# First attention of a transformer step on one Trainium2 core: sixteen products of ones ahead of the first turned scores, and every score and turned score product issued twice

## The chip, the cores and the metric

The kernel runs on one core of a Trainium2 chip, alone. A core has five engines that run their own instruction streams and meet at semaphores: TensorE (PE, matrix products into the PSUM banks), VectorE (DVE), ScalarE (ACT), GpSimd (POOL) and SyncE (SP), whose stream here only issues DMA copies. The metric is the device time of one execution in microseconds, the median over runs.

## The reference: what is computed

Eight batches of 128 rows by 512 columns pass four attention layers and four feed-forward layers, each behind a layer norm, each added to the residual. The change lies in the first attention. There the residual `x` (batch, 128 channels, 512 positions) is cut into 32 patches of 128 positions. Queries and keys come from the normed `x`, values from the context, with 8 heads of 8 channels each:

```python
scores = jnp.einsum('bhdi,bhdj->bhij', qh, kh) / jnp.sqrt(dh)
scores = jnp.where(mp[:, :, None, :] > 0, scores, -1e9)
attn = jax.nn.softmax(scores, axis=-1)
o = jnp.einsum('bhij,bhdj->bhdi', attn, vh).reshape(BN, DK, W)
o = gelu(o)
out = jnp.einsum('de,bew->bdw', Wo, o) + bo[:, None]
x = x + out * masks
```

## The kernel before: groups, steps and queues

**Tiling.** The work of the first attention is split into G0 = 16 groups: group g is batch g // 2 and one half of the eight heads (four heads). A group has four steps p = 0 to 3, one per patch of 128 positions. Step n = 4g + p makes a bank of 128 by 512 scores: 128 queries by four heads of 128 keys.

**Both ways round.** Each step makes its scores twice. `scores0` (line 1950) makes them with queries on the partitions, and VectorE takes the maximum of each row (line 1551). After the four steps of a group the maxima are split in two halves (`mhl`, lines 1558 and 1559), turned by TensorE (`turned_max0`, line 1979) and spread into blocks `mB` by VectorE (line 1566). `turned_scores0` makes the scores with keys on the partitions (line 1959) and adds the negated maxima by a second product into the same bank (line 1961, which waits for `mB`). ScalarE takes the exponential of that bank (line 1250, `probsT`), and `outputs0` (line 1971) multiplies by the values. `turned_outputs0` (line 1986) turns the outputs, and VectorE divides them by the sums.

**What a score product reads.** A product takes four heads at once. For that the keys (or queries) of a group stand in a block layout, `k0b` (or `q0b`), that SP's queue fills by four copies each (`blocks0`, line 910) once ScalarE has written `q0` and `k0`. For group g + 2 SP waits for the evicted queries and for the last turned product of group g (`a0_st`), issues the four copies of q, and only then the four of k. The scores of a group wait for the copies of k. The trace calls the buffers by shared names: `ring_l<-k` is the copy into `k0b`, `ring_h<-q` the one into `q0b`, `ring_l,q` the operands of a score product, `ring_h,k` those of a turned one.

**The order on TensorE** is written out by hand, for g from -1 to 15 and p from 0 to 3: the query products of group g + 2 (at p = 0, lines 1920 and 1921), the turned scores of step (g, p), the scores of step (g + 1, p), the turned outputs of group g - 1 (p = 0), the outputs of step (g, p - 1), the key products of group g + 2 (p = 1, lines 1928 to 1930), the values (p = 2, even g, lines 1936 and 1939) or the projection of a later batch (p = 2, odd g, lines 423 to 428 and 1912); after the four steps the outputs of step (g, 3) and the turning of the maxima of group g + 1. Banks 0 and 1 hold scores, 2 and 3 turned scores. From its third step on, a score product waits for the maximum taken two steps before (`a0_mx`) and a turned one for the exponential two steps before (`a0_e`).

**VectorE** runs, beside the maxima, a search for the largest entries of each context column that a later layer needs (lines 1519 and 1525): two pieces of it after each of the first three steps of a group, one while the maxima are turned.

A product in the kernel is a load of the weights and a product proper, two instructions in the trace (PEld and PE). `ones_r` is a tile of 128 by 512 ones of the same type as the operands; before the change single rows of it are used, to add a bias.

Of the kernel before, what the change touches and what calls it, by code (L numbers as in the profile page):

```python
# [21 lines left out]
P = 128  # L22
# [175 lines left out]
def program(nc, d, out):  # L198

    with ExitStack() as ctx:  # L200
# [3 lines left out]
        def sb(name, shape, dt=F32, where=ctx):  # L204
            return where.enter_context(nc.sbuf_tensor(name, shape, dt))
# [4 lines left out]
        bank = [ctx.enter_context(nc.psum_tensor(f"bank{i}", [P, 512], F32)) for i in range(8)]  # L210
# [15 lines left out]
        ones_r = sb("ones_r", [P, 512], F32R)  # L226
# [24 lines left out]
        k0 = sb("k0", [P, 3, D], F32R, e0)  # L251
# [31 lines left out]
        q0 = sb("q0", [P, 2, D], F32R, ea)  # L283
# [95 lines left out]
        q0b = ring_h[:, 0:8, :].rearrange("r (a p) (h j) -> r a p h j", a=2, h=4)  # L379
        k0b = ring_l[:, 0:8, :].rearrange("r (a p) (h j) -> r a p h j", a=2, h=4)  # L380
# [1515 lines left out]
        def _(t):  # L1896
# [8 lines left out]
            def projection0(b):  # L1905

                t.wait_ge(a0_c, b + 1)
                if b >= 1:
                    t.wait_ge(a0_ev, at0(2 * b - 1, "k"))
                c = slice(W0QK, W0QK + P)  # L1910
                mm3(bank[6][:], w0h[:, c], w0l[:, c], xnh[:, b % 2, :], xnl[:, b % 2, :], True, False)
                nc.tensor.matmul(bank[6][:], biasr[:, 0:P], ones_r[0:2, :], start=False, stop=True).then_inc(a0_pj, 1)

            def queries0(g):

                b, s = g // 2, g % 2
                t.wait_ge(a0_lo, b + 1)
                if g >= 1:
                    t.wait_ge(a0_ev, at0(g - 1, "q" if s == 0 else "v"))
                nc.tensor.matmul(bank[7][:], rep[:, 2 * s, :], qkh[:, :], start=True, stop=False)  # L1920
                nc.tensor.matmul(bank[7][:], rep[:, 2 * s + 1, :], qkl[:, :], start=False, stop=True).then_inc(a0_rp, 1)

            def keys0(g):

                b, s = g // 2, g % 2
                if s:
                    t.wait_ge(a0_ev, at0(g - 1, "k"))
                nc.tensor.matmul(bank[6][:], rep[:, 4 + 2 * s, :], qkh[:, :], start=True, stop=False)
                nc.tensor.matmul(bank[6][:], rep[:, 5 + 2 * s, :], qkl[:, :], start=False, stop=False)
                nc.tensor.matmul(bank[6][:], place[:, b, :], maskr[:, :], start=False, stop=True).then_inc(a0_rp, 1)  # L1930

            def values0(b):

                t.wait_ge(a0_ev, at0(2 * b, "q"))
                t.wait_ge(s_ctx[b % 2], 16 * (b // 2 + 1))
                nc.tensor.matmul(bank[7][:, 0:256].rearrange("j (p e) -> j p e", p=4), ones_r[0:2, 0:P],
                                 biasr[:, B0V:B0V + 64].unsqueeze(1).to_broadcast((2, 4, 64)), start=True, stop=False)
                for q in range(4):
                    ins = nc.tensor.matmul(bank[7][:, q * 64:(q + 1) * 64], ctx_n[:, b % 2, q * P:(q + 1) * P], w0v[:, :],
                                           start=False, stop=q == 3)  # L1940
                ins.then_inc(a0_rp, 1)

            def scores0(g, p):

                n, c = 4 * g + p, slice(p * P, (p + 1) * P)
                if p == 0:
                    t.wait_ge(s_k0b[g % 2], 64 * (g // 2 + 1))
                if n >= 2:
                    t.wait_ge(a0_mx, n - 1)
                nc.tensor.matmul(bank[n % 2][:], q0[:, g % 2, c], k0b[:, g % 2, p, :, :], start=True, stop=True).then_inc(a0_s, 1)  # L1950

            def turned_scores0(g, p):

                n, c = 4 * g + p, slice(p * P, (p + 1) * P)
                if p == 0:
                    t.wait_ge(s_q0b[g % 2], 64 * (g // 2 + 1))
                if n >= 2:
                    t.wait_ge(a0_e, n - 1)
                nc.tensor.matmul(bank[2 + n % 2][:], k0[:, g % 3, c], q0b[:, g % 2, p, :, :], start=True, stop=False)  # L1959
                t.wait_ge(a0_mb, g + 1)  # L1960
                nc.tensor.matmul(bank[2 + n % 2][:].rearrange("j (h i) -> j h i", h=4), pick4[:, p, :], mB[:, g % 2, :, :],  # L1961
                                 start=False, stop=True).then_inc(a0_st, 1)

            def outputs0(g, p):

                n = 4 * g + p
                t.wait_ge(a0_e, n + 1)
                if p == 0 and g >= 2:
                    t.wait_ge(a0_po, g - 1)
                for h in range(4):  # L1970
                    ins = nc.tensor.matmul(bank[4 + g % 2][32 * h:32 * h + 32, p * P:(p + 1) * P],
                                           v0[:, g // 2 % 2, p, 4 * (g % 2) + h, :], probsT[:, n % 3, h * P:(h + 1) * P],
                                           start=True, stop=True, tile_position=(0, 32 * h))
                ins.then_inc(a0_pv, 1)

            def turned_max0(g):

                t.wait_ge(a0_ml, g + 1)
                nc.tensor.transpose(bank[1][0:32, 0:P], mhl[:, :], ident[:, :]).then_inc(a0_mt, 1)

            def turned_outputs0(g):

                t.wait_ge(a0_pe, g + 1)
                for p in range(4):
                    c = slice(p * P, (p + 1) * P)
                    ins = nc.tensor.transpose(bank[4 + g % 2][:, c], pvs[:, g % 2, c], ident[:, :])
                ins.then_inc(a0_t, 1)
# [8 lines left out]
            keys0(0)  # L1996
            values0(0)
            t.wait_ge(su_mk, 3)
            for g in range(-1, G0):
                for p in range(4):  # L2000
                    if p == 0 and g + 2 < G0:
                        queries0(g + 2)
                    if g >= 0:
                        turned_scores0(g, p)
                    if g + 1 < G0:
                        scores0(g + 1, p)
                    if p == 0 and g >= 1:
                        turned_outputs0(g - 1)
                    if p >= 1 and g >= 0:
                        outputs0(g, p - 1)  # L2010
                    if p == 1 and g + 2 < G0:
                        keys0(g + 2)
                    if p == 2 and g + 2 < G0 and g % 2 == 0:
                        values0(g // 2 + 1)
                    if p == 2 and g + 3 < G0 and g % 2:
                        projection0((g + 3) // 2)
                if g >= 0:
                    outputs0(g, 3)
                if g + 1 < G0:
                    turned_max0(g + 1)  # L2020
            turned_outputs0(G0 - 1)
# [23 lines left out]
            for b in range(B):  # L2045
# [4 lines left out]
                c = slice(b * P, (b + 1) * P)  # L2050
# [17 lines left out]
            for b in range(B):  # L2068
# [3 lines left out]
                for k in range(KT):  # L2072
                    c = slice(k * P, (k + 1) * P)
# [21 lines left out]
            for b in range(B):  # L2095
# [3 lines left out]
                for k in range(KT):  # L2099
                    c = slice(k * P, (k + 1) * P)  # L2100
# [29 lines left out]
            for b in range(B):  # L2130
# [4 lines left out]
                c = slice(b * P, (b + 1) * P)  # L2135
# [6 lines left out]
            for half in range(2):  # L2142
                for k in range(KT):
                    kc, c = slice(k * P, (k + 1) * P), slice(half * HALF, (half + 1) * HALF)
# [110 lines left out]
            for i, group in enumerate(FGROUPS):  # L2255
                for f in group:
                    for half in range(2):
                        n = 2 * f + half
                        if n >= 2:
                            t.wait_ge(g_h, n - 1)  # L2260
                        for j in range(2):
                            uh, ul = unit(u + j)
                            for k in range(KT):
                                kc, c = slice(k * P, (k + 1) * P), slice(half * HALF, (half + 1) * HALF)
# [5 lines left out]
                for b in range(B):  # L2270
# [3 lines left out]
                    c = slice(b * P, (b + 1) * P)  # L2274
# [26 lines left out]
            for n in range(66):  # L2301
                h, b = n // B, n % B
                if n < 64:
# [3 lines left out]
                    c = slice(b * P, (b + 1) * P)  # L2307
# [4 lines left out]
                if 0 <= m < 64:  # L2312
# [3 lines left out]
                    for r in range(4):  # L2316
                        c = slice(r * P, (r + 1) * P)
# [15 lines left out]
                if m >= 0:  # L2333
# [3 lines left out]
                    for r in range(4):  # L2337
                        uh, ul = unit(U_L3X + 8 * (m // 8) + 4 + r)
                        c = slice(r * P, (r + 1) * P)
# [25 lines left out]
            for n in range(34):  # L2365
                if n < 32:
# [5 lines left out]
                    w, c = slice(i4 * P, (i4 + 1) * P), slice(half * HALF, (half + 1) * HALF)  # L2372
# [18 lines left out]
            for b in range(B):  # L2391
                if b >= 4:
                    t.wait_ge(x_done, XD_L3F + b - 3)
                c = slice(b * P, (b + 1) * P)
# [23 lines left out]
```

## Time and profile before

| what | value |
|---|---|
| median of 3 runs | 1654.74 us (1654.24 to 1656.63) |
| the profiled execution | 1655.96 us |
| its span, first to last instruction | 1654.2 us |
| TensorE busy, share of the span | 89% |
| VectorE, ScalarE, GpSimd | 59%, 33%, 32% |
| first attention, about 44 to 360 us | 16 groups |

The profile is of one execution. The products' times in it reach from start to the end of their result, so products that follow one another overlap; what a product costs in a row is the distance of the starts. "Granted clock" or PEclk is the share of full speed that the chip recorded for TensorE; its two levels here are 0.50 (1.2 GHz) and 1.00 (2.4 GHz). A wait is put down to what ended it.

### The profile page before, as it was taken

The numbers are of one execution on the slowest core, as the hardware profiler recorded it, in microseconds if no ns is written. First come the engines' busy times: TensorE is split into PE (matmuls) and PEld (weight loads), VectorE is DVE, ScalarE is ACT, GpSimd is POOL, SyncE is SP. The second block draws the span as 40 slices with busy tenths as digits, with TensorE's granted clock in tenths as the row PEclk, the third lists the DMA queues.
The fourth block names the chain that finished last, engine by engine and source line by source line (L and its number), as shares of the span: only waits on it lengthen the run. The fifth ranks groups of instructions, "written<-read, shape, count | busy, mean of one in ns | idle before, by whom it ended". The sixth has DMA issues, their size and how long they took to land.

```text
span 1654.2 us, 20269 instructions
## 1 busy us (share of the span) xinstructions
PE 1477.4 (89%) x6854; PEld 1055.1 (64%) x6854; DVE 981.1 (59%) x2158; ACT 547.8 (33%) x1414; POOL 531.9 (32%) x531
## 2 busy tenths in 40 slices
PE   0788888877888989999899998899999999999898
PEld 0344444434766677676678776777777777777555
DVE  2565666655768334888322245677777777777543
ACT  1223222233342213454323113334434334434332
POOL 4100000004523232341312113545545545443163
PEclk9999999999999979999899999999999999999799
DMA  5111111112313210010111104111111111110001
GB/s 157 53 39 37 33 32 33 28 36 90 96 58 102 64 51 1 8 33 1 39 39 51 39 1 147 32 58 51 46 58 51 46 58 51 46 48 4 7 1 51
DMA packets 63481, 77.52 MB, mean 47 GB/s; under 512 B 7138, under 2 KB 34018, under 8 KB 63252
## 3 DMA queue, kind: packets, MB, share of 16 engines
q1 hardware_dynamic: 62416, 74.99, 14.9%
q8 instruction: 56, 0.92, 0.2%
q10 hardware_dynamic: 964, 1.25, 0.2%
q14 instruction: 45, 0.37, 0.1%
HBM read 57.34 MB, written 10.49 MB: 41 GB/s over the span
## 4 chain that ended last, share of the span: by engine, by line
PE 70%; DVE 12%; issue 5%; POOL 4%; SPq 4%; DMA 3%; ACT 2%; POOLq 0%; DVEq 0%; ACTq 0%
PE bank L423 15%; PE bank L428 14%; PE bank L427 14%; SPq L910 3%; PE bank L2331 3%; PE bank L1961 2%; PE bank L2309 2%; PE bank L1950 2%; PE bank L2224 2%; DMA ring_l<-k 2%; PE bank L1959 2%; PE bank L2206 2%; PE bank L490 1%; DVE xn L1807 1%; PE bank L2318 1%
## 5 line engine op out<-in xcount | busy, mean ns | idle before, releaser
L1012 POOL TENSOR_TENSOR ring_l<-stage,ring_h 128x512 fp32r<-128x512 f32 x133 | 179.0, 1363 | 235.6 <-ACT ring_h L1168 235.6
L423 PE MATMUL bank<-xTh_b,ring_h 128*128 128x512 f32 x464 | 191.3, 412 | 2.8 <-issue 1.5
L427 PE MATMUL bank<-xTl_b,ring_h 128*128 128x512 f32 x464 | 185.4, 400 | 0.0
L428 PE MATMUL bank<-xTh_b,ring_l 128*128 128x512 f32 x464 | 185.2, 399 | 0.0
L1119 POOL TENSOR_TENSOR q<-xn 128x512 f32<-128x512 f32 x64 | 82.2, 1284 | 220.6 <-DVE xn L1807 220.6
L423 PE MATMUL bank<-ring_h,o3h 128*128 128x512 f32 x256 | 125.7, 491 | 0.8 <-issue 0.8
L1446 ACT ACTIVATE probs<-bank,nbias 128x128 f32<-128x128 f32 x256 | 90.5, 366 | 54.7 <-DVE nbias L1831 54.7
L1437 ACT ACTIVATE probsT<-bank 128x512 f32<-128x512 f32 x64 | 38.3, 598 | 205.6 <-PE bank L2318 205.6
L423 PEld LDWEIGHTS bank<-xTh_b,ring_h 128*128 128x128 f32 x464 | 88.8, 191 | 23.2 <-issue 4.4
L428 PEld LDWEIGHTS bank<-xTh_b,ring_l 128*128 128x128 f32 x464 | 88.5, 191 | 21.7
L428 PE MATMUL bank<-ring_h,o3l 128*128 128x512 f32 x256 | 101.0, 395 | 0.0
L427 PEld LDWEIGHTS bank<-xTl_b,ring_h 128*128 128x128 f32 x464 | 88.8, 191 | 18.5
L427 PE MATMUL bank<-ring_l,o3h 128*128 128x512 f32 x256 | 100.1, 391 | 0.0
L1551 DVE TENSOR_REDUCE mraw<-bank 128x4 f32<-128x512 f32 x64 | 43.9, 686 | 89.7 <-PE bank L1950 89.6
L1250 ACT ACTIVATE probsT<-bank,bcol,scol 128x512 f32<-128x512 f32 x64 | 49.7, 777 | 138.6 <-PE bank L1961 138.6
L1168 ACT ACTIVATE ring_h<-stage 128x512 fp32r<-128x512 f32 x133 | 79.2, 628 | 34.7 <-DMA stage<-in_units_dram 18.1
L1807 DVE TENSOR_TENSOR xn<-bank,sinT 64x512 f32<-64x512 f32 x128 | 88.1, 688 | 1.7
L1034 POOL TENSOR_TENSOR xnl<-xn,xnh 128x512 fp32r<-128x512 f32 x8 | 10.1, 1263 | 221.0 <-ACT xnh L1195 221.0
L1841 DVE TENSOR_TENSOR o3l<-bank,o3h 128x512 fp32r<-128x512 f32 x64 | 44.3, 692 | 61.2 <-ACT o3h L1456 61.2
L1821 DVE TENSOR_TENSOR X<-X,bank 128x512 f32<-128x512 f32 x64 | 44.0, 688 | 54.2 <-PE bank L428 53.7
L1761 DVE TENSOR_TENSOR hid<-silu,bank 128x512 f32<-128x512 f32 x22 | 15.1, 688 | 97.9 <-PE bank L428 97.9
L1144 POOL TENSOR_TENSOR probs<-probs,rsums 128x512 f32<-128x512 f32 x64 | 67.1, 1048 | 17.6 <-DVE rsums L1837 17.6
(327 smaller groups left out, 3535.0 us busy)
## 6 DMA issues: line engine op xcount, KB each, us to landing
stage<-in_units_dram SPq DMA_DIRECT2D x133, 256.0 KB, 3.2
ring_h<-q SPq DMA_DIRECT2D x64, 64.0 KB, 2.0
ring_l<-k SPq DMA_DIRECT2D x64, 64.0 KB, 2.1
raw_k<-kvs SPq DMA_DIRECT2D x16, 256.0 KB, 2.1
raw_v<-kvs SPq DMA_DIRECT2D x16, 256.0 KB, 2.0
kraw<-raw_k SPq DMA_DIRECT2D x16, 256.0 KB, 3.4
v<-raw_v SPq DMA_DIRECT2D x16, 256.0 KB, 3.0
stage<-in_context_dram SPq DMA_DIRECT2D x8, 256.0 KB, 3.1
```

The source lines that it names most:

```text
L423: ins = nc.tensor.matmul(out_ap, wh, mh, start=start, stop=False)
L427: nc.tensor.matmul(out_ap, wh, ml, start=False, stop=False)
L428: return nc.tensor.matmul(out_ap, wl, mh, start=False, stop=stop)
L910: nc.sync.dma_start(f32(to[rows, g % 2, :, h, :]), f32(by_tile(fro[rows, :]))).then_inc(signal[g % 2], 16)
L1012: nc.gpsimd.tensor_tensor(ring_l[:, place_of(u), :], stage[:, u % STAGE, :], f32(ring_h[:, place_of(u), :]), ALU.subtract).then_inc(w_lo, 1)
L1119: nc.gpsimd.tensor_tensor(dst, xn[:, (at - 1) % 2, :], xn[:, 2 + (at - 1) % 2, :], ALU.add).then_inc(a3_ad, 1)
L1144: nc.gpsimd.tensor_tensor(pb, pb, rsums[:, n % 4, :].unsqueeze(2).to_broadcast((P, 4, P)), ALU.mult).then_inc(a3_pn, 1)
L1168: nc.scalar.activation(ring_h[:, place_of(u), :], stage[:, u % STAGE, :], ACT.Copy).then_inc(w_hi, 1)
L1250: nc.scalar.activation(probsT[:, n % 3, :], bank[2 + n % 2][:], ACT.Exp, bias=bcol[:, at:at + 1], scale=scol[:, at:at + 1]).then_inc(a0_e, 1)
L1446: ins = nc.scalar.activation(probs[:, n % 3, c], bank[n % 2][:, c], ACT.Exp, bias=nbias[:, n % 4, r:r + 1], scale=-1.0, accum_out=psums[:, ...
L1807: ins = nc.vector.tensor_tensor(xn[to, 2 + i % 2, :], src[fro, :], sinT[to, c], ALU.mult)
L2331: nc.tensor.matmul(bank[3 + m % 2][:], v3[:, m % 8, :], probsT[:, m % 3, :], start=True, stop=True).then_inc(a3_pv, 1)
```

## The change

Three edits, all on TensorE's stream in the first attention. A score product is issued twice with the same operands into the same bank; the second carries the signal, and as it starts the bank anew it leaves the same scores. A turned score product is likewise issued twice; the second starts the bank, and the mask product adds to it as before. And after the four score steps of group 0 (g = -1 in the loop) sixteen products of ones by ones go into bank 3, which no one reads before the next turned score starts it anew.

```diff
                 if n >= 2:
                     t.wait_ge(a0_mx, n - 1)
+                nc.tensor.matmul(bank[n % 2][:], q0[:, g % 2, c], k0b[:, g % 2, p, :, :], start=True, stop=True)
                 nc.tensor.matmul(bank[n % 2][:], q0[:, g % 2, c], k0b[:, g % 2, p, :, :], start=True, stop=True).then_inc(a0_s, 1)
...
                 if n >= 2:
                     t.wait_ge(a0_e, n - 1)
+                nc.tensor.matmul(bank[2 + n % 2][:], k0[:, g % 3, c], q0b[:, g % 2, p, :, :], start=True, stop=True)
                 nc.tensor.matmul(bank[2 + n % 2][:], k0[:, g % 3, c], q0b[:, g % 2, p, :, :], start=True, stop=False)
                 t.wait_ge(a0_mb, g + 1)
...
             t.wait_ge(su_mk, 3)
+
+            def busy_pe(n):
+
+                for _ in range(n):
+                    nc.tensor.matmul(bank[3][:], ones_r[:, 0:P], ones_r[:, :], start=True, stop=True)
+
             for g in range(-1, G0):
...
                 if g >= 0:
                     outputs0(g, 3)
+                if g < 0:
+                    busy_pe(16)
                 if g + 1 < G0:
                     turned_max0(g + 1)
```

## Rows read from the trace of the kernel before

**Rows 1.** The page: busy time of the engines, and the clock in 40 slices.
```profile
PE 1477.4 (89%) x6854; PEld 1055.1 (64%) x6854; DVE 981.1 (59%) x2158; ACT 547.8 (33%) x1414; POOL 531.9 (32%) x531
...
PEclk9999999999999979999899999999999999999799
```

**Rows 2.** Busy time by stretch: PE, PEld, DVE, ACT, POOL, PEclk, DMA share, GB/s.
```profile
75.00:345.00 270.00, 232.88 (x864) 114.53 (x867) 168.65 (x740) 77.62 (x120) 10.02 (x8) 1.00 0.14 35
...
360.00:380.00 20.00, 18.79 (x53) 10.20 (x53) 18.17 (x31) 6.81 (x11) 1.68 (x5) 1.00 0.24 66
```

**Rows 3.** The chain of waits, 215 to 242 us: start, us, what.
```profile
227.70 0.43 PE bank L1929
...
234.55 0.73 PE bank L1961
...
239.88 2.01 DMA ring_l<-k
...
241.94 0.79 PE bank L1950
```

**Rows 4.** TensorE's products in order of time, one group: start, us, line, operands.
```profile
222.87 0.79 PE L1950 MATMUL bank<-ring_l,q 128*128 128x512 f32 x1 [1.33 <-DMA ring_l<-k]
...
226.91 0.80 PE L1928 MATMUL bank<-qkh,rep 128*128 128x512 f32 x1
227.50 0.63 PE L1929 MATMUL bank<-qkl,rep 128*128 128x512 f32 x1
228.06 0.79 PE L1930 MATMUL bank<-maskr,place 8*128 8x512 f32 x1
228.78 0.80 PE L1959 MATMUL bank<-ring_h,k 128*128 128x512 f32 x1
...
234.48 0.79 PE L1961 MATMUL bank<-mB,pick 32*128 32x512 f32 x1
```

**Rows 5.** TensorE's products in the last layer, in order of time.
```profile
1604.17 0.50 PE L2386 MATMUL bank<-gel_h,down_h 128*128 128x512 f32 x1
1604.51 0.39 PE L2387 MATMUL bank<-gel_h,down_l 128*128 128x512 f32 x1
1604.73 0.39 PE L2388 MATMUL bank<-gel_l,down_h 128*128 128x512 f32 x1
1605.05 0.49 PE L423 MATMUL bank<-tTh,ring_h 32*128 32x512 f32 x1
```

**Rows 6.** Busy time by short stretch, columns as in rows 2.
```profile
429.00:432.00 3.00, 3.00 (x8) 2.31 (x7) 2.72 (x5) 0.00 (x0) 1.63 (x2) 0.50 0.06 23
...
573.00:576.00 3.00, 3.00 (x15) 2.47 (x14) 3.00 (x7) 2.50 (x4) 2.08 (x2) 1.00 0.78 265
...
784.00:787.00 3.00, 2.89 (x6) 1.78 (x6) 0.07 (x1) 0.00 (x0) 2.43 (x8) 0.50 0.00 0
787.50:789.00 1.50, 0.00 (x0) 0.00 (x0) 1.50 (x6) 0.00 (x0) 0.80 (x3) 1.00 0.00 0
```

**Rows 7.** TensorE's waits, 75 to 345 us: in total, times, longest.
```profile
PE bank L1950 <- DMA ring_l<-k: 20.2, 14, 2.6
PE bank L1979 <- DVE mhl L1559: 16.1, 14, 2.2
```

**Rows 8.** TensorE's products around the first turning of maxima, in order of time.
```profile
62.42 0.80 PE L1950 MATMUL bank<-ring_l,q 128*128 128x512 f32 x1
66.92 0.39 PE L1979 MATMUL bank<-ident,mhl 128*32 128x128 f32 x1 [3.70 <-DVE mhl L1559]
```

**Rows 9.** Four products that end long waits of TensorE (the wait in brackets).
```profile
413.61 0.50 PE L423 MATMUL bank<-cTh,ring_h 128*128 128x512 f32 x1 [2.87 <-POOL cTl L1046]
...
427.77 0.47 PE L423 MATMUL bank<-ring_h,lowT_h 128*128 128x512 f32 x1 [1.83 <-DVE lowT_l L636]
...
571.66 0.47 PE L423 MATMUL bank<-ring_h,lowT_h 128*128 128x512 f32 x1 [1.83 <-DVE lowT_l L636]
...
1545.05 1.96 PE L490 MATMUL bank<-ident,xn 128*128 128x128 f32 x8 [2.71 <-DVE xn L463]
```

## The prediction, made before the result was known

> **What bounds the kernel now.** I read the page first. TensorE is busy for 89% of the span and the clock line is at nine tenths nearly everywhere [rows 1], so the kernel looks bound by TensorE at full clock. That is not so in the first attention, which is all the change touches. I took the busy time there by stage: TensorE is busy 232.9 of 270 us, VectorE 168.7 us, and the granted clock says 1.00 [rows 2]. The starts say otherwise. In one group of heads, a product of 512 columns that needs no wait comes 0.43 us after the one before (its time on the chain), and a product whose weights are not loaded ahead starts 0.72 us before the next [rows 3, 4]. Late in the kernel the same products start 0.22 to 0.23 us and about 0.33 us apart [rows 5]. In the stretch from 429 to 432 us, where the clock is reported as 0.50, eight products share three microseconds [rows 6], as slow as in the attention. 512 columns in 0.43 us is 1.2 GHz. I go by the starts: the first attention runs at the lower of the two levels, 1.2 instead of 2.4 GHz, and the 1.00 in that stretch is not to be believed.
>
> Next I followed the chain of waits through one group. It goes through TensorE from the first score product at 222.87 to the last turned product (its mask product starts at 234.48), then through the SP queue, which issues eight copies (blocks of q, then of k), then through the landing of the last copy, and back to TensorE at 241.94 [rows 3, 4]. So a period is 11.61 us of TensorE and 7.46 us from the mask product over SP to the next score: 19.07 us. In these 7.46 us TensorE has less work than time. It waits for the copy (20.2 us in 14 groups) and for the maxima of VectorE (16.1 us in 14) [rows 7]. VectorE's 168.7 us in 270 are 12.0 us per period [rows 2]: it would be the bound only below 12 us.
>
> **The change part by part.** All sums are against the profiled execution, 1655.96 us; its span is 1654.2 us and some 1.8 us lie around it. The median of the runs is 1654.74, 1.2 us less.
>
> *The sixteen products of ones.* They stand between the last score of group 0 (62.42) and the turning of its maxima, where TensorE waits 3.70 us for VectorE [rows 8]. At 0.43 us each they take 6.9 us, which is 3.2 us late; if half of them run at 0.23 us they take 5.3 us, 1.6 us late. I take 2 us. Ahead of the rise at 787 us the engine ran six products of 512 columns in a row [rows 6], so sixteen should raise the clock; I put no doubt on that.
>
> *The doubled products at the lower level.* 128 products are added, 64 scores and 64 turned scores. The second has the operands of the first and no wait before it, so its weights load while the first runs: 0.43 us each. The near bound below is the 0.23 us of the upper level, the one above 0.72 us, a load that is not covered. Of the eight in a period, two (the score of the fourth step and the first turned product of the next group) fall into the 7.46 us in which TensorE waits for SP and VectorE anyway, and cost nothing as long as those waits last. The six others stand on the chain: 6 x 0.427 = 2.56 us per group, 41 us in 16 groups. With the products of ones that is **+43 us** if the clock never stays up. At 0.72 us each it would be +28 us more, the far end.
>
> *The same at the upper level.* Eight of the products in the 11.61 us are spaced 0.70 to 0.73 us, 5.74 us together; three more stand at 0.56 to 0.59 (one of the eight and two of the three are in [rows 4]). At full clock an uncovered load makes a product cost 0.34 + 0.32 - 0.23 = 0.43 us (two starts of [rows 5], less one plain product), so the eight save 2.3 us, the three some 0.7 us. The rest of the segment (outputs, transposes, values: 4.13 us) has small products; between no gain and half I take the ratio of the large ones, 0.23 to 0.43, which saves 1.9 us. Six second products add 6 x 0.23 = 1.4 us, and the mask product ends 0.3 us sooner after its start (0.79 against 0.50 us). 19.07 - 4.9 + 1.4 - 0.3 = 15.3 us. VectorE's 12.0 us still fit. A group at full clock is thus 3.8 us faster than before, one at half clock 2.56 us slower.
>
> *Sum.* With w groups at full clock the change is **43 - 6.36 w us**. It breaks even at w = 6.8 of 16; with fifteen it is -52 us. After the attention nothing moves: from 360 to 380 us VectorE is busy 18.2 of 20 us [rows 2], so that stage does not follow TensorE's clock.
>
> **How many groups keep the clock.** What is late next, at full clock, is again SP: period 15.3 us, of which TensorE waits more, not less. Between the mask product of the fourth step and the next group's score lie still some 7.2 us. TensorE has in them two score products, two rounds of outputs, the turning of the maxima, two query products, two turned products and masks, 3.4 us by the prices above. It waits nearly 4 us per group, in pieces: for VectorE's maxima (VectorE needs some 11 us from the first score, its 12.0 us less the last piece of its search; TensorE is there after 10), and for the copy of k, up to about 2 us. What do such waits do to the clock? In the trace there are nine waits of TensorE of 1.8 us or more that begin or end at full clock. Seven were followed by a fall to 1.2 GHz within some 2 us or inside the wait: those that end at 427.77, 448.84, 603.30, 783.96, 789.60, 1048.18 and 1545.05. Two were not, 413.61 and 571.66. In [rows 9] stand four of the nine, and in [rows 6] the clock after 427.77 (429 to 432 us, 0.50) and after 571.66 (573 to 576 us, 1.00). So a group is more likely to lose the clock than to keep it: after the products of ones, one or two groups run fast. To rise again the engine ran, in this trace, six to ten products of 512 columns without a gap. The attention before has at most three in a row without an uncovered load and never rises in 300 us; the change makes pairs, and rows of four (two queries, two turned). I expect that to bring the clock back once or twice, for a group or so each. I take w = 3: 43 - 19 = +24 us, 1680 us by the profiled execution, **1679 us** by the median.
>
> The Trainium skill (TensorE: Matmul & The Clock Gate, "A second HAM failure mode: psum-queue depth-cycling") says that a TensorE that pauses often between groups of products sees its clock go back and forth, and loses throughput by it. The trace agrees as far as the falls above go.
>
> **The rivals.**
> 1. *The clock never comes back* (w at most 0.5): the pairs stay broken by a load before every first product and mask, as in the 300 us of before. +40 to +43 us, 1696 to 1699. For it: no rise in the attention before. Against it: denser work. 0.17.
> 2. *The clock holds through most groups* (other side: faster). The place is the pause of TensorE between the fourth step and the next group's first score, its price 6.36 us per group; it decides from seven groups. For it: two of nine long waits left the clock up, and if the wait is cut in pieces of a microsecond the waits of [rows 7] (mean 1.4 and 1.2 us) are shorter than those that lowered it. With 8 to 12 groups 1623 to 1648 us (0.13), with 13 or more 1604 to 1616 us (0.10). By the table of the Trainium skill (TensorE: Matmul & The Clock Gate, "Why this matters for your kernels") only idle gaps longer than those worked out here throw the clock back, which would give the 1604 us; the fall after a wait of 1.83 us at 427.77 speaks against it.
> 3. *It balances* (w near 7): 1653 to 1659 us, 0.05.
> 4. *The second products are not what they seem*: either their loads are not covered (1699 + 28 = 1727 us, 0.02), or they are hidden in waits everywhere and only the clock's gain is left (0.02, faster).
>
> **How the numbers follow.** Forecast (w from 1 to 6, 1661 to 1693 us) 0.51. The range must hold eight in ten: forecast 0.51, rival 1 0.17, rival 3 0.05, and the nearer half of rival 2's first part, down to w = 9 (43 - 57 = -14 us), 0.07: 1641 to 1700 us. A measurement of this kernel tells 0.2%, 3.3 us, from no change. Faster: 0.13 + 0.10 + 0.02 = 0.25. Same: 0.05. Slower: 0.51 + 0.17 + 0.02 = 0.70. The likeliest case's own range is 1661 to 1693 us.
>
> **What would show it.** Right: after the products of ones, 512 columns start 0.23 us apart; within the first groups a fall is recorded, in or just after a wait of TensorE before the maxima or the first score; from there periods of about 21.6 us, with first and second product 0.59 us apart, and of about 15.3 us wherever the clock is up. The chain still passes SP's copies in each period. The stages after the attention have their lengths of before. As the falls hang on where the waits lie, the runs should differ by more than the 2.4 us of before. Wrong: periods near 15 us from first to last (rival 2), no rise in the products of ones, or second products that start 0.72 us after the first.

## The result and the profile after

The changed kernel takes 1669.14 us (median of six runs, 1664.09 to 1680.17) against 1654.91 us for the kernel before (six runs, 1653.54 to 1656.63). The ratio is 1.0096, with a 95% interval of 1.0065 to 1.0128: slower by 1%. The forecast was slower, 1679 us in a range of 1641 to 1700. The profiled execution took 1680.17 us, 24.2 us more than that of before; it is the slowest of the six, so its trace shows more loss than the median has. The ratios leave out one run that counts as slow, 1682.09 us of the second products alone, and are not quotients of the two medians.

The page of the changed kernel, answering to [rows 1]:

```profile
PE 1509.3 (90%) x6998; PEld 1074.9 (64%) x6998; DVE 980.6 (58%) x2158; ACT 547.7 (33%) x1414; POOL 532.3 (32%) x531
...
PEclk9955556565899998999899999999999999999799
```

TensorE has 144 more products (128 second products and 16 of ones) and 32 us more busy time; VectorE, ScalarE and GpSimd have what they had. The clock line now says 5 and 6 in slices 3 to 10. It says what the starts of [rows 3, 4] said before: the first attention runs mostly at the lower level. Where the view said 1.00 in [rows 2], the record had not yet seen an event: the first in the kernel before is a rise at 398.2 us, up to which products of 512 columns start 0.43 us apart and behind which they start 0.23 us apart.

The first group in the trace of the changed kernel, TensorE's products in order of time (start, us, line, operands, in brackets the wait), answering to [rows 8]:

```profile
63.68 0.80 PE L1950 MATMUL bank<-ring_l,q 128*128 128x512 f32 x1
64.27 0.63 PE L1951 MATMUL bank<-ring_l,q 128*128 128x512 f32 x1
64.70 5.19 PE L2005 MATMUL bank<-ones_r 128*128 128x512 f32 x16
69.73 0.27 PE L1981 MATMUL bank<-ident,mhl 128*32 128x128 f32 x1
...
71.28 0.50 PE L1950 MATMUL bank<-ring_l,q 128*128 128x512 f32 x1
71.61 0.40 PE L1951 MATMUL bank<-ring_l,q 128*128 128x512 f32 x1
71.85 0.40 PE L1960 MATMUL bank<-ring_h,k 128*128 128x512 f32 x1
...
82.36 0.28 PE L1981 MATMUL bank<-ident,mhl 128*32 128x128 f32 x1 [1.67 <-DVE mhl L1559]
...
84.01 0.49 PE L1963 MATMUL bank<-mB,pick 32*128 32x512 f32 x1 [0.38 <-DVE mB L1566]
86.08 0.80 PE L1950 MATMUL bank<-ring_l,q 128*128 128x512 f32 x1 [1.58 <-DMA ring_l<-k]
```

Ahead of the ones, the second product starts 0.59 us after the first and the next 0.43 us later: low level. The sixteen take 5.03 us, which fits some seven at 0.43 and nine at 0.23 us. From there first and second start 0.33 us apart and the next 0.24 us later: full level. The next turning of maxima follows after 12.63 us. But TensorE waits 1.67 us for the maxima and 1.58 us for the copy of k, and the score at 86.08 is back to 0.80 us. One group ran fast.

Busy time by stretch in the changed kernel (start and end, length, PE, PEld, DVE, ACT, POOL, PEclk, DMA share, GB/s), cut where the recorded clock changes:

```profile
70.00:84.50 14.50, 12.45 (x72) 6.40 (x71) 12.64 (x53) 5.18 (x8) 1.26 (x1) 1.00 0.12 28
84.50:98.00 13.50, 11.92 (x39) 6.00 (x38) 6.52 (x29) 3.99 (x6) 0.00 (x0) 0.51 0.04 10
98.50:105.00 6.50, 4.37 (x29) 2.13 (x28) 5.30 (x22) 1.37 (x2) 0.00 (x0) 1.00 0.26 61
105.00:279.50 174.50, 159.20 (x548) 80.45 (x547) 95.53 (x416) 45.19 (x70) 7.50 (x6) 0.50 0.12 30
279.50:282.50 3.00, 0.79 (x3) 0.18 (x1) 0.00 (x0) 1.84 (x3) 0.00 (x0) 1.00 0.51 106
...
286.00:299.50 13.50, 9.88 (x64) 5.03 (x63) 10.31 (x45) 5.42 (x9) 1.26 (x1) 1.00 0.17 39
```

After the ones' stretch the clock comes back six times: at 98.5 and 286 us for 6.5 and 13.5 us, and at 279.5, 340.5, 358 and 375 us for 3 to 3.5 us. One of the short ones stands above: TensorE is busy for 0.79 of its 3 us, and in the other three for 0.5 to 1.9 us. There the clock is up mostly while the engine waits, where it gains little.

The chain of waits through one group at the low level, changed kernel (start, us, what), answering to [rows 3]:

```profile
238.93 0.80 PE bank L1950
239.72 0.43 PE bank L1951
...
241.00 0.43 PE bank L1960
241.43 0.43 PE bank L1961
...
253.17 0.73 PE bank L1963
...
258.50 2.01 DMA ring_l<-k
...
260.56 0.79 PE bank L1950
```

The chain is the one of before: products, SP's copies, the landing, the next score. The period is 21.63 us against 19.07, and six second products stand on it with 0.43 us each. TensorE's waits, changed kernel, 60 to 380 us, answering to [rows 7] (total, times, longest):

```profile
PE bank L1950 <- DMA ring_l<-k: 20.4, 13, 2.5
PE bank L1981 <- DVE mhl L1559: 12.0, 15, 2.0
```

Where the 24 us went: the first product behind the attention (line 2039, 2029 before) starts at 388.76 us against 360.67, 28.1 us later. All of the loss is made in the attention. Some 4 us come back in later stages, where the clock falls in other places. The output product behind the second attention, first in the kernel before and then in the changed one:

```profile
783.96 0.79 PE L423 MATMUL bank<-ring_h,onT_h 128*128 128x512 f32 x1 [2.00 <-POOL onT_l L1103]
```

```profile
809.34 0.50 PE L423 MATMUL bank<-ring_h,onT_h 128*128 128x512 f32 x1 [2.00 <-POOL onT_l L1103]
```

The same wait of 2.00 us was followed by the low level in one profile and not in the other. The lag is 25.4 us here and 24.1 us at the next long wait (789.60 against 813.71).

### The profile page after: what moved, and what is told of

It is laid out like the page before. It is cut to its first block, busy times and chain, and to the rows that moved or that the text cites. A ratio compares the mean times of both kernels' runs of the same rounds, so it can differ in the third digit from the quotient of the medians.

```text
span 1678.4 us, 20557 instructions
## 1 busy us (share of the span) xinstructions
PE 1509.3 (90%) x6998; PEld 1074.9 (64%) x6998; DVE 980.6 (58%) x2158; ACT 547.7 (33%) x1414; POOL 532.3 (32%) x531
## 4 chain that ended last, share of the span: by engine, by line
PE 70%; DVE 12%; issue 5%; POOL 4%; SPq 4%; DMA 3%; ACT 2%; POOLq 0%; DVEq 0%; ACTq 0%
PE bank L423 15%; PE bank L428 13%; PE bank L427 13%; SPq L910 3%; PE bank L2341 3%; PE bank L1950 2%; PE bank L1963 2%; PE bank L2319 2%; PE bank L2234 2%; DMA ring_l<-k 2%; PE bank L1960 2%; PE bank L2216 2%; PE bank L490 1%; DVE xn L1807 1%; PE bank L2328 1%
```

## The experiments

All diffs are against the changed kernel, the later ones cut to the lines that are new in them. No kernel leaves out work of the reference: all that they add or remove are second products, and products of ones that nobody reads. Each ratio is against the kernel before, run beside it on the same chip.

**Ones alone.** Both second products are taken out.

```diff
-nc.tensor.matmul(bank[n % 2][:], q0[:, g % 2, c], k0b[:, g % 2, p, :, :], start=True, stop=True)
...
-nc.tensor.matmul(bank[2 + n % 2][:], k0[:, g % 3, c], q0b[:, g % 2, p, :, :], start=True, stop=True)
```

> The change with the sixteen products of ones alone; scores and turned scores are issued once. If the second products only cost time on the chain (2.56 us per group at 1.2 GHz) and the clock is lost in TensorE's waits, the clock rises in the products of ones, holds for one to three groups and then stays down to the end of the attention: 4 to 12 us less than before, 1643 to 1651 us, and one single stretch at full clock. If it is the second products that cost nothing (hidden in waits) and something else made the change slower, this kernel stays near the changed one, 1664 to 1680 us. If products once issued hold the clock as well, some 1600 us.

Measured: 1649.55 us (1649.17 to 1651.51, six runs), ratio 0.9967 [0.9956, 0.9979], against 1655.31. The clock is up from the ones to 81 us, one group follows after 11.14 us, and the rest of the attention is as before. By stretch in this kernel:

```profile
82.00:340.00 258.00, 222.36 (x809) 108.68 (x808) 161.07 (x710) 74.73 (x115) 8.75 (x7) 0.50 0.14 35
```

One fast group less the ones' delay is worth 5.8 us. Without second products nothing brings the clock back in these 258 us.

**Second products alone.** The sixteen ones are taken out.

```diff
-                if g < 0:
-                    busy_pe(16)
```

> The change without the sixteen products of ones: scores and turned scores twice. If the price of a second product is 0.43 us for six of eight in a group, and the clock rises rarely, 1655 + 41 less 6.4 us for each group at full clock: with none to two such groups 1683 to 1696 us, above the changed kernel by the one to three groups that the products of ones buy. If the second products' loads are not covered, 1710 to 1724 us. If the second products bring the clock up by themselves soon after the start, as low as the changed kernel or lower, 1640 to 1670 us.

Measured: 1665.92 us (1652.38 to 1682.09, ten runs), ratio 1.0048 [1.0016, 1.0081]. The likeliest case of the expectation missed: it gave the second products none to two fast groups. They raise the clock by themselves, its last case, and more often than that. TensorE's products in this kernel:

```profile
93.77 0.63 PE L1961 MATMUL bank<-ring_h,k 128*128 128x512 f32 x1
...
94.99 0.50 PE L1950 MATMUL bank<-ring_l,q 128*128 128x512 f32 x1
95.33 0.40 PE L1951 MATMUL bank<-ring_l,q 128*128 128x512 f32 x1
...
105.00 0.34 PE L1981 MATMUL bank<-ident,mhl 128*32 128x128 f32 x1 [2.03 <-DVE mhl L1559]
105.10 0.77 PE L1920 MATMUL bank<-qkh,rep 128*128 128x512 f32 x1
```

The rise lies between a turned pair and a score pair, the fall at the end of the wait for the maxima. Seven such stretches (from 95, 112, 194, 211, 272.5, 289.5 and 306.5 us, 10 to 13.5 us each) make some 78 us, five groups of 15.3 us. By the prediction's working without the ones that is 41 - 6.36 x 5 = +9 us; the profiled execution of 1663.08 us is 7.8 us above the kernel before. With and without the ones the intervals overlap: beside second products the ones buy nothing that can be seen.

**Scores alone twice, turned scores alone twice.** One pair is taken out, the other and the ones stay.

```diff
-nc.tensor.matmul(bank[2 + n % 2][:], k0[:, g % 3, c], q0b[:, g % 2, p, :, :], start=True, stop=True)
```

> The change with the scores twice and the turned scores once, products of ones kept. Three of four second products lie on the chain: 3 x 0.43 = 1.28 us per group at 1.2 GHz, 20.5 us in sixteen, and about 2 us for the products of ones; a group at full clock is some 5.2 us faster than one at half. If each second product costs the same whichever it is, and fewer of them bring the clock back less often (one to four groups at full clock), 1657 to 1673 us. If it is the second scores that bring the clock back, as low as 1640 us; if the waits decide on the clock alone and the second products are hidden, 1649 us as with the products of ones alone.

```diff
-nc.tensor.matmul(bank[n % 2][:], q0[:, g % 2, c], k0b[:, g % 2, p, :, :], start=True, stop=True)
```

> The mirror of it: turned scores twice, scores once. The same price, 1.28 us per group at 1.2 GHz: 1657 to 1673 us with one to four groups at full clock. The first turned score of a group has no uncovered load behind the query products, so the row there grows to four products; if such rows bring the clock back, more groups are at full clock than with the scores twice, 1640 to 1660 us. If the second turned scores were hidden behind the wait for the blocks of maxima, 1649 us.

Measured: 1670.34 us (1668.84 to 1672.95, ratio 1.009 [1.0073, 1.0107]) and 1672.88 us (1670.14 to 1673.27, ratio 1.0105 [1.009, 1.012]), four runs each, against 1654.87. By stretch, scores twice and then turned scores twice:

```profile
82.00:340.00 258.00, 229.42 (x801) 114.23 (x799) 147.30 (x654) 69.96 (x108) 8.79 (x7) 0.50 0.13 31
```

```profile
82.00:340.00 258.00, 229.78 (x801) 114.23 (x799) 148.76 (x651) 69.96 (x108) 8.75 (x7) 0.50 0.13 31
```

In neither profile does one kind alone bring the clock back. What remains is their price: three per group on the chain, 3 x 0.427 x 16 = 20.5 us, with the ones 22.5, less one fast group (3.8 + 1.3 us): +17.4 us. Measured +15.5 and +18.0. The full change has twice the products on the chain and is no slower; only with both kinds together does a profile show the clock come back now and then.

**Waits filled, products twice.** Six ones stand before each turning of maxima and four before the first score of each group, so that TensorE works while it waits.

```diff
+                    if p == 0 and 0 <= g < G0 - 1:
+                        busy_pe(4)
                     if g + 1 < G0:
                         scores0(g + 1, p)
...
-                if g < 0:
-                    busy_pe(16)
+                if g + 1 < G0:
+                    busy_pe(16 if g < 0 else 6)
```

> The changed kernel with products of ones in TensorE's two waits of each group: six ahead of the turning of the maxima, four after the first turned scores of a group, where it waits for the copy of k. If the clock is lost in these waits, it now holds from the first products of ones to the last group: periods of 15 to 15.6 us, 1603 to 1616 us. If the clock falls for another reason (the loads between the products, the small products), the clock goes down as before and ten more products at 0.43 us stand in each group, of which about 2.5 us fit into the waits: 1690 to 1740 us.

Measured: 1616.42 us (1609.18 to 1625.75, four runs), ratio 0.978 [0.9734, 0.9827], against 1655.31. By stretch:

```profile
75.00:227.00 152.00, 138.48 (x761) 74.60 (x760) 114.60 (x498) 54.92 (x85) 8.92 (x7) 1.00 0.18 44
```

The clock holds for 152 us on end, with the same second products. Up to the last group it falls twice, for some 3 us each, both times at the end of a wait for the copy of k that outlasted its four ones (2.04 us to 227.23 and 1.82 us to 275.19). From 305.9 us, in the last group, it is low again. Periods are 13.8 to 16.6 us, one 18.1 (15.3 forecast). The median lies just above the 1603 to 1616 us expected. So the loss lies in TensorE's waits, and the fill is what was lacking.

**Waits filled, products once.** As above with both second products out, and eight instead of six before the maxima.

```diff
-nc.tensor.matmul(bank[n % 2][:], q0[:, g % 2, c], k0b[:, g % 2, p, :, :], start=True, stop=True)
...
-nc.tensor.matmul(bank[2 + n % 2][:], k0[:, g % 3, c], q0b[:, g % 2, p, :, :], start=True, stop=True)
...
+                    busy_pe(16 if g < 0 else 8)
```

> The products of ones at the start, eight more ahead of each turning of the maxima and four after the first turned scores of each group, but every score and turned score once. If waits alone decide on the clock, the second products are not needed: the clock holds, a period is 14.2 to 14.6 us (15.3 less 6 x 0.23 us, or VectorE's 12 us with its own waits), 1585 to 1600 us. If the second products are needed to keep the clock, it falls in the first groups, and with twelve more products at 0.43 us per group the time is 1680 to 1710 us.

Measured: 1596.05 us (1585.44 to 1598.94, four runs), ratio 0.9631 [0.9598, 0.9665]. That is 20.4 us under the kernel with second products; at 0.23 us each, six per group, these cost 22 us at full clock by the prediction's price. Up to the last group three falls are left, at 129.5, 225 and 256 us. (From 286.5 us, in the last group, the clock is low, and stays so to 337.7 us; the other filled kernels are at the low level there too.) TensorE's products at the first:

```profile
128.83 0.50 PE L1950 MATMUL bank<-ring_l,q 128*128 128x512 f32 x1 [2.14 <-DMA ring_l<-k]
...
129.55 0.78 PE L1959 MATMUL bank<-ring_h,k 128*128 128x512 f32 x1
```

This wait was longer than its fill. The two others lie elsewhere, at the end of a values step, with no wait near; they come up again below.

**Only one wait filled.** Products once; ten ones before the maxima and none before the score, or six before the score and none before the maxima (behind group 0's sixteen).

```diff
+                    busy_pe(16 if g < 0 else 10)
```

> Scores and turned scores once, products of ones at the start, and ten more only ahead of each turning of the maxima; the wait for the copy of k is left as it is. If the wait for the maxima (2.0 us at full clock in the changed kernel) is the one that loses the clock, the clock holds nearly throughout: 1585 to 1600 us. If the wait for the copy (1.6 us there) loses it as well, the clock falls in some of the groups and each such group pays ten products of ones: 1600 to 1650 us. If it never holds, up to 1700 us.

```diff
+                    if p == 0 and 0 <= g < G0 - 1:
+                        busy_pe(6)
```

> The mirror of it: six products of ones only after the first turned scores of each group, where TensorE waits for the copy of k; the wait for the maxima is left. If the wait for the maxima is the one that loses the clock, it falls in most groups: six more products at 0.43 us, of which 1.3 us fit into the wait, 1640 to 1675 us. If either wait alone is harmless and only both together lose the clock, it holds here too: 1590 to 1610 us.

Measured: 1612.14 us (1608.97 to 1617.78, ratio 0.9745 [0.9722, 0.9768]) and 1623.25 us (1620.47 to 1644.35, ratio 0.9836 [0.9774, 0.9898]), four runs each, against 1654.87. With the maxima's wait filled, the clock falls seven times up to the last group. Four of the falls lie in a wait for the copy or within 2 us behind one, the other three (74.5, 143 and 269 us) at the end of a values step. TensorE's products in this kernel, one fall of each kind:

```profile
101.89 0.79 PE L1950 MATMUL bank<-ring_l,q 128*128 128x512 f32 x1 [1.49 <-DMA ring_l<-k]
...
140.99 0.50 PE L1950 MATMUL bank<-ring_l,q 128*128 128x512 f32 x1
141.42 0.43 PE L1971 MATMUL bank<-probsT,v 128*32 128x128 f32 x8
...
142.08 1.33 PE L1939 MATMUL bank<-w0v,stage 128*128 128x64 f32 x8
143.17 0.77 PE L1959 MATMUL bank<-ring_h,k 128*128 128x512 f32 x1
```

The second kind has no wait: behind a row of small products (outputs, bias, values) the next large one takes 0.77 us. With the copy's wait filled instead, it falls twelve times: nine times in the wait for the maxima or within 2 us behind it, three times (79.6, 196 and 216 us) behind small products without such a wait. TensorE's products in that kernel:

```profile
99.36 0.29 PE L1979 MATMUL bank<-ident,mhl 128*32 128x128 f32 x1 [2.26 <-DVE mhl L1559]
...
101.46 2.93 PE L2003 MATMUL bank<-ones_r 128*128 128x512 f32 x6
104.19 0.63 PE L1950 MATMUL bank<-ring_l,q 128*128 128x512 f32 x1
```

and by stretch, before and after the rise at 107 us:

```profile
100.00:106.50 6.50, 6.33 (x16) 3.91 (x14) 2.59 (x9) 1.84 (x3) 0.00 (x0) 0.51 0.29 77
107.00:117.00 10.00, 7.67 (x55) 3.85 (x54) 9.83 (x45) 4.20 (x7) 1.26 (x1) 1.00 0.14 34
```

Either wait, left open, lowers the clock, but not in every group: the maxima's nine times, the copy's four. I had expected 1640 to 1675 us of the second kernel, as the maxima's wait stayed open; I had not counted that behind six ones in the other wait the clock comes back in nearly every group.

**How much fill.** Eight or twelve ones before the maxima, seven before the score, products once.

```diff
+                        busy_pe(7)
...
+                    busy_pe(16 if g < 0 else 8)
```

> The filled kernel (scores and turned scores once) with seven instead of four products of ones ahead of each group's first score, eight ahead of the turning. In the filled kernel the clock was seen to fall after a wait of 2.14 us for the copy of k. If that wait is what still loses it, the clock now holds in all groups; the three more products overrun the shorter of these waits by up to 0.5 us a group, so 1588 to 1600 us, with less spread than the 13 us of the filled kernel. If the clock falls all the same, 1600 to 1620 us.

```diff
+                    busy_pe(16 if g < 0 else 12)
```

> The same with twelve ahead of the turning of the maxima. If the wait for the maxima still loses the clock at times, this holds it better than eight: 1588 to 1600 us and the least spread. If eight were enough, the four more overrun the wait in every second group by up to 1 us each and nothing is won: 0 to 8 us above the kernel with eight.

Measured: 1592.35 us (1589.01 to 1594.6, ratio 0.9623 [0.9605, 0.9641]) and 1597.97 us (1593.29 to 1604.11, ratio 0.9671 [0.9646, 0.9696]), four runs each, against 1653.58. The first has the lowest median here; the intervals of the kernel above with eight and four and of the last one below overlap its own. By stretch, eight and seven:

```profile
175.00:283.00 108.00, 100.64 (x574) 56.55 (x572) 86.64 (x407) 39.13 (x59) 2.60 (x2) 1.00 0.18 45
```

and its chain of waits through the end of one group:

```profile
225.57 0.60 DVE mraw L1551
...
226.63 0.05 DVE mhl L1559
...
227.87 0.60 DVE mB L1566
...
228.51 0.49 PE bank L1961
229.00 1.81 PE bank L2003 x7
```

VectorE is busy 80% of that stretch, and the chain now goes through its search and maxima instead of SP. The seven ones ahead of the score (line 2003) stand on it too, with 1.81 us. Four more ones win nothing and cost 0.5%: the clock is already up, and VectorE is now on the chain, at periods of some 14 us, above the 12.0 us of work that the prediction counted as its bound. Up to the last group one fall at the end of a values step is left in either kernel (134 us with eight, 107 us with twelve); with eight there is one more, at 171.4 us, among the ones behind two waits of 0.7 and 0.6 us.

**The row of small products.** Four ones are put ahead of the value products, into the kernel with ten ones before the maxima and into the one with eight and seven.

```diff
                     if p == 2 and g + 2 < G0 and g % 2 == 0:
+                        busy_pe(4)
                         values0(g // 2 + 1)
```

> Products once, ten ones before each turning of maxima, none before the score, and now four ones ahead of the value products of each later batch (seven steps). In the profile without them the clock fell seven times: four times in or right behind a wait for the copy of k, and three times (74.5, 143 and 269 us) at the end of a row of small products, outputs and values, with no wait near. Theory: that row lowers the clock as a wait does; broken by four ones, those falls go and the four at the copy stay; each low stretch there was 6.5 to 10.5 us long and cost 3 to 5 us, the ones cost at most 7 x 4 x 0.23 = 6.5 us: 1600 to 1612 us against 1612. Rival: the row of small products has no part in it, and the falls there come from waits further back; as many falls as before at the same places, and the ones only cost: 1612 to 1619 us.

> The fastest kernel so far (products once, eight ones before the maxima, seven before the score, 1592 us) with four ones ahead of the value products of each later batch. Its profile had a fall at 134 us at the end of a values step without a wait near, and one at 171.5 us within the ones before a score, behind two waits of 0.7 and 0.6 us. Theory: the first kind goes, the ones are partly hidden as VectorE sets the pace: 1588 to 1594 us and no fall at a values step. Rival: the row of small products has no part in it; falls stay where they were and the ones cost up to 6.5 us: 1593 to 1599 us.

Measured: 1622.89 us (1621.91 to 1627.98, ratio 0.9814 [0.9796, 0.9832]) and 1593.83 us (1593.04 to 1594.85, ratio 0.9628 [0.9614, 0.9643]), four runs each, against 1655.64. In neither profile does the clock fall at one of the seven values steps; without the four ones three and one falls stood there. So, in one profile of each, breaking the row takes those falls away. But the time did not follow. In the first kernel six falls came up to the last group, each in a wait for the copy or within some 2 us behind one, as here:

```profile
113.75 0.50 PE L1950 MATMUL bank<-ring_l,q 128*128 128x512 f32 x1 [1.50 <-DMA ring_l<-k]
...
115.42 0.80 PE L1950 MATMUL bank<-ring_l,q 128*128 128x512 f32 x1
```

Each was followed by 13 to 17 us at the low level, against 7 to 10 us behind the three falls at a values step without the four ones. In all the clock is low there for 85 us, against 82 us without the four ones: the falls moved to the copy's wait more than they went, and the kernel is slower than either side of the expectation had it. In the second the clock holds for 198 us on end:

```profile
70.00:268.50 198.50, 191.87 (x1049) 108.67 (x1049) 150.43 (x702) 76.13 (x118) 10.45 (x8) 1.00 0.18 42
```

Its time is the same as without the four ones (0.9628 against 0.9623): one fall less at a values step is worth no more than the added products cost. It falls at 268.7 us, behind other small products, and in the last group.

## Why the prediction was right

**Direction and mechanism held; the size less well** (14.2 us slower by the median, 24 forecast). The forecast case came: the clock comes up with the ones, falls in TensorE's waits, comes back now and then, and is too seldom up to pay for the second products. The first two signs that it named stand in the trace: 0.23 us spacing behind the ones, and a fall behind the next group's waits.

- *The attention runs at 1.2 GHz*: shown. In the kernel with the ones alone, whose products behind them are those of before, the record has events and says 0.50 for 258 us. The granted 1.00 in [rows 2] was rightly not believed.
- *The ones, 2 us late*: the turning of maxima is 2.81 us later than in [rows 8], of which the score ahead of it is 1.26 us later already (0.37 us of it from the first score on, the rest by second scores). The ones cost 1.55 us, near the lower of the two figures worked out.
- *Second products, 0.43 us each, six on the chain, period 21.6 us*: six in the chain above, and 21.63 us. The two kernels with one kind only, +15.5 and +18.0 us against +17.4 worked out, price them again. The uncovered load (rival 4) is refuted.
- *Period 15.3 us at full clock*: 13.8 to 16.6 us where the filled kernel with second products holds the clock, its ten ones per group included.
- *The clock is lost in TensorE's waits*: shown by filling them, one and both. Not complete: the filled kernels also lose it behind a row of small products without a wait, and in the two profiles with four ones in that row they do not. The trace of the kernel before had such a fall already, which a count that starts from long waits can't find. Behind this row, with no wait ahead of it and one of 0.78 us after it, the granted clock goes from 1.00 (484 to 486.5 us) to 0.50 (487 to 493.5 us):

```profile
484.06 2.76 PE L2089 MATMUL bank<-rows,bands 128*128 128x32 f32 x24
```

- *w = 3*: at the end of the attention of the profiled execution the loss is 28.1 us, and 43 - 28.1 = 14.9 us are 2.3 groups' gain at 6.36 us. The stretches at full clock, from the rise within the ones on, add up to 51 us, 3.3 groups, but four of them lie mostly in waits. "Once or twice, for a group or so each" fits the two long returns. The median, +14.2 us, would be 4.5 groups at the same price, so w is the **term that was mis-sized**, and the 1679 us was 10 us too high. That it is the fast groups is worked out, not seen, as only the slowest run has a trace; the granted clock recorded with each run fits it: 0.887 and 0.889 in the two slowest, 0.894 to 0.899 in the four others.
- *After the attention nothing moves*: not quite; 28.1 us became 24.2. That the total of the profiled execution met the +24 us of the working is partly this luck.
- *Runs differ by more than 2.4 us*: 16 us here and 30 us without the ones. That the falls hang on where the waits happen to lie is my reading, and it can't be all: up to the ones TensorE's stream is the same in three profiles, and the clock came up at 60.1 us in the filled kernel with second products, at 67.6 us, within the ones, in the changed kernel, and at 94.9 us in the kernel without the ones. What makes one run differ from the next is not shown.

**One idea fell.** The prediction let the ones bring "one or two groups" and the second products as many again. Alone, the ones bring one group (-5.8 us), and the second products, in the profile without the ones, five. What in the denser row brings the clock back stays open; shown is only that in these profiles both kinds were needed.

**Rival 2** (the clock holds) had the right place and price: with the waits filled the same second products give 1616 us, 38.9 us less than before, by 43 - 6.36 w the time of thirteen groups. It failed on its condition, that waits of one to two microseconds spare the clock. The Trainium skill (TensorE: Matmul & The Clock Gate, "Why this matters for your kernels") lets only longer idle gaps than these throw the clock back. This case's traces disagree in part of the waits: a score product takes 0.79 us right behind a wait of 1.49 us that began at full clock, and the low level follows one of 2.03 us, while the wait of 2.00 us to 809.34 us left the clock up.

## What to carry to other kernels

Read the clock from the distance of the starts before believing a busy share: an engine at 90% can stand at half speed, and the remedy here lay in its waits, not in more work elsewhere. Idle products put into the waits that lower the clock gave 3.8%, while the same engine's useful products issued twice cost 1%, since they lengthen the chain where it is slow. Look for each place that lowers the clock, rows of small products among them, since falls go on at each one left open, and stop when another engine sets the pace.

## What the runs showed of the hardware that I had not expected

- The profile gives the clock as 1.00 up to the first recorded event, whatever the level is: through the whole first attention in the kernel before [rows 2], and up to a rise at 94.9 us in the kernel without the ones, where score products until 92 us take 0.80 us and from 94.99 us 0.50. The Trainium skill (TensorE: Matmul & The Clock Gate, "Seeing it yourself") warns that recorded clock events can't be fully trusted. In the rows shown here the events themselves fit the starts of the products; what misleads is the time ahead of the first.
- Two kinds of second products did together what neither did alone: seven stretches at full clock in one profile, against none in 258 us in the two others.
- The clock falls without a wait too, behind eight output, one bias and eight value products in 1.75 us (141.42 to 143.17 us in the kernel with ten ones before the maxima).
- Equal waits have unequal outcomes: the wait of 2.00 us ahead of the output product of the second attention was followed by the low level in the profile of before and left the clock up in the one after.
- The clock can come up when it is of no use: four times for 3 to 3.5 us in the changed kernel, with TensorE mostly waiting.
